# Sorted-pairs expert kernel: six more tiles brought back by products, gathers ahead of scatters, weights on y, x and b3 summed early

## The chip, the cores and the metric

The kernel runs on one core of a Trainium2 chip. The core has a matrix engine (PE, with its weight loads shown as PEld), a vector engine (DVE), a scalar engine (ACT), GpSimd (POOL), and SP, which here only issues transfers; all of them run their own instruction streams and meet at semaphores. Sixteen DMA engines move data between HBM and the core's memory (SBUF); PE writes to the accumulator memory (PSUM). The metric is device time in microseconds. Before the change it is 103.24 us, the median of three runs (102.84 to 106.5).

## The reference

Two layers over x of 2 x 512 tokens with 128 channels. The first is a mixture of eight experts, each token using two; the second a rotation, which is one 128 x 128 matrix on the channels.

```python
var = mean(x * x, axis=-1)
gate = (rms_w * x * rsqrt(var + 1e-6)) @ wg_W + wg_b + (cond @ gg_W + gg_b)
gate_w = softmax(gate)                       # 8 experts
topk_w, topk_i = top_k(gate_w, 2)            # cw: the two weights, 0 elsewhere
h1 = relu(x @ W1[e] + b1[e])                 # 128 -> 256
h2 = relu(h1 @ W2[e] + b2[e])                # 256 -> 256
out_e = h2 @ W3[e] + b3[e]                   # 256 -> 128
x = x + sum over e of cw[e] * out_e
x = x + rotate(x)                            # the same as x @ (I + R)
```

## The kernel before

There are 2048 (token, expert) pairs. The kernel sorts them by expert into 23 tiles of 128 rows, each of one expert; `TILES = (PAIRS + E * (P - 1)) // P`. Everything is written out by hand in program order for each engine, with a semaphore for each dependency; nothing is reordered.

*Head.* SP loads x (transposed, and by token), the small operands (`sm`, which holds the identity, the q vectors and the ranks), the biases and b3. PE runs nine products of zeros as a warm-up (L633), then the gate (L638). DVE sums squares, POOL makes `rinv` (L355), DVE makes the logits and, in a chain of small steps, the two experts of each token (`chosen`), their ranks by PE (L646), the ends of each expert's stretch of tiles (`ends`, L530), and each pair's slot. Sixteen one-hots `in_row` (L550) on DVE and `in_tile` (ACT L416) give by products (L656) the row of the pairs tensor that stands in each slot: `pair_row`, and from it `token_row` (L557). DVE then makes `expert_i`, the expert of each tile (L559 to L562), which SP reads to load that tile's weights. PE makes the bias columns of each tile (L663), then the b3 part: cw is transposed (L666), copied by ACT (L418, behind `in_tile`), and multiplied into the accumulators `acc` (L672), which hold the output sums, transposed, for both batches. The last products of the head (L675) bring the weights cw to the slots of the last three tiles (`cw_place`).

*Tiles.* For each tile j, POOL gathers 128 rows of x by an indirect transfer (L384), PE transposes them (`turn`, L682), ACT copies them out, and three layers follow on PE (`layer1` L690, `layer2` L700, `layer3` L710), with the two halves of h evicted by ACT (L434) and DVE (L587). PE's order is layer1(j), turn(j+1), layer3(j-1), layer2(j). For the first 20 tiles DVE copies the result to one of four y buffers (L594) and POOL scatters its rows to a scratch tensor `y_dram` in HBM (L390). POOL's order is six gathers, then by turns a scatter and a gather; gather j waits until x buffer j - 6 has been transposed. SP loads each tile's weights, 512 KB, into one of six buffers when layer3(j-6) is done.

*Late tiles.* The last three tiles (`LATE = 3`) are not scattered. ACT and DVE scale their result by `cw_place` in two parts (`y_hi`, `y_lo`) that together keep float32's precision, and PE adds both to `acc` through a one-hot `back` of 128 x 1024 (`bring_back`, L719); DVE makes the three one-hots during tiles 8 to 10 (L603).

*End.* When all scatters have landed, SP loads the scratch tensor back (`y_all`, four loads, L319). DVE weights and adds the two rows of each token and x itself (L618, L621), PE adds them to `acc` by products with the identity (L751), ACT copies the sums out (L466), PE multiplies by I + R (`mix`, L745), and ACT and DVE evict the blocks, which ACT and SP store.

Of the kernel before, what the change touches and what calls it, by code (L numbers as in the profile page):

```python
# [64 lines left out]
LATE = 3  # L65
GATHERS, WEIGHTS, STORES = 6, 6, 4
# [12 lines left out]
def moe_rotate(nc, x, x_t, small, gate_rows, weights, biases, b3, out):  # L79
# [3 lines left out]
    with ctx:  # L83
# [139 lines left out]
        x_rows_in = [sem(f"x_rows_in{i}") for i in range(GATHERS)]  # L223
        y_out = [sem(f"y_out{i}") for i in range(STORES)]
# [69 lines left out]
        def _(sp):  # L294
# [20 lines left out]
            for n in range(STORES):  # L315
                sp.wait_ge(y_out[n], 16 * len(range(n, SCATTERED, STORES)))
# [507 lines left out]
```

## Time and profile before

| | us |
|---|---|
| time, three runs | 102.84, 103.24, 106.5 |
| time of the profiled execution | 103.34 |
| its span, first to last instruction | 101.5 |
| PE busy | 72.7 (72%) |
| POOL busy | 54.4 (54%) |
| DVE busy | 48.1 (47%) |
| ACT busy | 29.7 (29%) |
| POOL's gathers, 23 | 22.4 |
| POOL's scatters, 20 | 20.9 |
| mean granted clock of PE | 0.87 of 2.4 GHz |

The span is cut by engine and by line. An engine's busy share is a mean over stages: the head up to about 31 us, in which DVE, POOL and PE take turns, the tiles up to about 88 us, and the tail. A wait is put down to whatever released it last. "x16" is the number of instructions in a row; a float32 product of 128 columns appears as two of them.

### The profile page before, as it was taken

To read this page: it belongs to the slowest core of one execution; us is meant where nothing else is said; L and a number is where in the kernel's file an instruction comes from. 1 tells how busy PE (TensorE), PEld (TensorE's weight loads), DVE (VectorE), ACT (ScalarE), POOL (GpSimd) and SP (SyncE) were. 2 spreads that over 40 slices of the span, in tenths; PEclk is the share of its full clock that TensorE was granted. 3 is DMA by queue.
4 is the path that set the end of the run, shared out by engine and by line. 5 is a ranking of instruction groups with operands and counts; after the bars stand their busy time and mean duration, and the time that the engine had idled before them with its cause. 6 is when DMAs were issued, how large, how long until landed. Compare 5 with 4: busy or idle time off the path is not lost.

```text
span 101.5 us, 1829 instructions
## 1 busy us (share of the span) xinstructions
PE 72.7 (72%) x529; PEld 63.3 (62%) x530; DVE 48.1 (47%) x159; ACT 29.7 (29%) x85; POOL 54.4 (54%) x79
## 2 busy tenths in 40 slices
PE   6880010809997999978888875877883999967880
PEld 2280010508685999967777775876773999945760
DVE  5572889976000254542347452333342354428920
ACT  3130102000102354643343332333332446320350
POOL 5937771017760037777777787777777776000000
PEclk9995555555555699999999999999999999999999
DMA  2968000003999927988888877499866731076024
GB/s 50 297 208 362 0 0 0 0 3 95 255 303 324 387 61 289 291 255 296 268 254 244 295 250 271 50 271 291 242 209 236 269 57 36 0 229 184 0 80 127
DMA packets 9921, 18.63 MB, mean 183 GB/s; under 512 B 1629, under 2 KB 5919, under 8 KB 9784
## 3 DMA queue, kind: packets, MB, share of 16 engines
q1 hardware_dynamic: 7672, 15.37, 46.1%
q0 software_dynamic: 1408, 2.63, 10.6%
q10 hardware_dynamic: 832, 0.53, 1.8%
q8 instruction: 4, 0.07, 0.3%
q14 instruction: 5, 0.04, 0.2%
HBM read 15.89 MB, written 2.88 MB: 185 GB/s over the span
## 4 chain that ended last, share of the span: by engine, by line
DMA 32%; PE 20%; POOL 14%; DVE 14%; issue 12%; SPq 2%; ACT 2%; POOLq 0%; ACTq 0%; DVEq 0%
DMA x_rows<-x,token_row 20%; POOL y_dram L390 8%; DMA x_tok<-x 5%; DMA y_all<-y_dram 4%; POOL x_rows L384 4%; PE bank L700 4%; PE acc L672 4%; DMA y_dram<-y,pair_row 3%; DVE in_row L550 3%; PE bank L690 3%; PE bank_x L682 2%; PE bank_y L663 2%; PE bank_y L710 2%; POOL rinv L355 2%; PE bank L745 2%
## 5 line engine op out<-in xcount | busy, mean ns | idle before, releaser
L384 POOL DMA_INDIRECT x_rows<-x,token_row x23 | 22.4, 974 | 13.6 <-DVE token_row L557 6.9
L390 POOL DMA_INDIRECT y_dram<-y,pair_row x20 | 20.9, 1047 | 13.0 <-DVE y L594 7.6
L700 PE MATMUL bank<-h,w 128*128 128x128 f32 x184 | 25.3, 282 | 0.0
L587 DVE TENSOR_SCALAR h<-bank,bias_tile 128x128 f32<-128x128 f32 x46 | 16.1, 351 | 18.9 <-PE bank L700 14.8
L434 ACT ACTIVATE h<-bank,bias_tile 128x128 f32<-128x128 f32 x46 | 16.9, 368 | 22.6 <-PE bank L700 19.8
L700 PEld LDWEIGHTS bank<-h,w 128*128 128x128 f32 x184 | 23.3, 198 | 0.4 <-ACT h L434 0.3
L690 PE MATMUL bank<-x_cols,w 128*128 128x128 f32 x92 | 14.7, 283 | 0.4 <-ACT x_cols L426 0.4
L710 PE MATMUL bank_y<-w,h 128*128 128x128 f32 x92 | 14.3, 278 | 0.0
L682 PE MATMUL bank_x<-sm,x_rows 128*128 128x128 f32 x23 | 7.3, 319 | 8.7 <-DMA x_rows<-x,token_row 8.3
L690 PEld LDWEIGHTS bank<-x_cols,w 128*128 128x128 f32 x92 | 12.6, 199 | 0.7 <-ACT x_cols L426 0.7
L594 DVE COPY y<-bank_y 128x128 f32<-128x128 f32 x20 | 5.8, 292 | 14.1 <-PE bank_y L710 12.5
L710 PEld LDWEIGHTS bank_y<-w,h 128*128 128x128 f32 x92 | 12.1, 190 | 0.1
L426 ACT ACTIVATE x_cols<-bank_x 128x128 f32<-128x128 f32 x23 | 6.4, 277 | 16.4 <-PE bank_x L682 16.4
L682 PEld LDWEIGHTS bank_x<-sm,x_rows 128*128 128x128 f32 x23 | 3.3, 146 | 11.2 <-DMA x_rows<-x,token_row 10.9
L656 PE MATMUL bank<-in_tile,in_row 128*128 128x48 bf16 x16 | 2.1, 218 | 4.1 <-DVE in_tile L548 4.1
L646 PE MATMUL bank<-chosen,above 128*128 128x72 bf16 x1 | 0.2, 219 | 6.3 <-DVE chosen L517 6.3
L656 PEld LDWEIGHTS bank<-in_tile,in_row 128*128 128x128 bf16 x16 | 1.4, 106 | 4.8 <-ACT in_tile L416 4.2
L633 PE MATMUL acc<-zero 128*128 128x512 bf16 x9 | 3.7, 590 | 0.9 <-POOL zero L336 0.9
L646 PEld LDWEIGHTS bank<-chosen,above 128*128 128x128 bf16 x1 | 0.1, 103 | 6.4 <-issue 6.4
L672 PEld LDWEIGHTS acc<-cw_rows,b_blocks 64*128 64x128 f32 x16 | 3.5, 327 | 0.8 <-ACT cw_rows L418 0.8
L663 PE MATMUL bank_y<-expert,bias_rows 8*128 8x24 f32 x8 | 2.0, 401 | 2.6 <-DVE expert L565 2.6
L672 PE MATMUL acc<-cw_rows,b_blocks 64*128 64x128 f32 x16 | 3.8, 427 | 0.0
(125 smaller groups left out, 74.6 us busy)
## 6 DMA issues: line engine op xcount, KB each, us to landing
w<-weights SPq DMA_DIRECT2D x23, 512.0 KB, 5.1
y_dram<-y_all SPq DMA_DIRECT2D x1, 1024.0 KB, 3.9
y_all<-y_dram SPq DMA_DIRECT2D x4, 256.0 KB, 3.6
x_tok<-x SPq DMA_DIRECT2D x2, 256.0 KB, 4.6
x_rows<-x,token_row POOLq DMA_INDIRECT x23, 4.7
y_dram<-y,pair_row POOLq DMA_INDIRECT x20, 4.8
xT<-x_t SPq DMA_DIRECT2D x1, 256.0 KB, 3.1
xT<-x_t ACTq DMA_DIRECT2D x1, 256.0 KB, 4.0
```

The costliest lines, as they stand in the source:

```text
L384: nc.gpsimd.indirect_dma_start(x_rows[i][:, :], None, tokens, bass.IndirectOffsetOnAxis(ap=token_row[:, j:j + 1], axis=0)).then_inc(x_rows ...
L390: nc.gpsimd.indirect_dma_start(y_dram, bass.IndirectOffsetOnAxis(ap=pair_row[:, j:j + 1], axis=0), y[i][:, :], None, bounds_check=PAIRS - ...
L426: fn(x_cols[j % 2][:, :], bank_x[:, 0:P], ACT.Copy).then_inc(x_cols_done, 1)
L434: fn(h[j % 2][:, 0, :], ps[0][:, 0:P], ACT.Relu, bias=bias_tile[:, MC * layer, j:j + 1]).then_inc(mine, 1)
L587: ts(h[j % 2][:, 1, :], ps[1][:, 0:P], bias_tile[:, MC * layer + 1, j:j + 1], 0.0, ALU.add, ALU.max).then_inc(mine, 1)
L594: nc.vector.tensor_copy(y[j % STORES][:, :], bank_y[:, 0:H]).then_inc(y_done, 1)
L663: last = mm(bias_ps[:, c * TPAD:(c + 1) * TPAD], bias_rows[:, :, c], expert_01[0:E, :], start=True, stop=True)
L672: mm(acc[c // TB][:, c % TB * P:(c % TB + 1) * P], b3_blocks[:, c, :], cw_rows[:, :], start=False, stop=False)
L682: nc.tensor.transpose(bank_x[:, 0:P], x_rows[j % GATHERS][:, :], ident).then_inc(x_turned, 1)
L690: mm(bank_1[c][:, 0:P], w[j % WEIGHTS][:, W1_AT + c * P:W1_AT + (c + 1) * P], x_cols[j % 2][:, :], start=True, stop=True).then_inc(l1_done, 1)
L700: last = mm(bank_2[m][:, 0:P], w[j % WEIGHTS][:, at:at + P], h1[j % 2][:, c, :], start=c == 0, stop=c == MC - 1)
L710: last = mm(bank_y[:, 0:H], h2[j % 2][:, c, :], w[j % WEIGHTS][:, at:at + H], start=c == 0, stop=c == MC - 1)
```

## The change

- Nine late tiles in the place of three: 14 tiles are scattered, nine brought back by products. The one-hots are made during tiles 0 to 8.
- Every gather has a buffer of its own. POOL issues eight gathers, then after each scatter two gathers; each scatter has a buffer of its own too. There are twelve weight buffers in the place of six; SP loads four weights at once and the others from when gather 0 has landed.
- The weights cw are brought to the slots of all tiles (72 columns a product in the place of 9), and DVE multiplies by them when it evicts y (L595 of the changed kernel). The sum of `y_all` is then a plain addition of two halves, for each batch one, which DVE makes ahead of the last tile's evictions.
- x goes into `acc` by two products with the identity in the head, in the place of two products of zeros; b3 goes into `acc` ahead of the row products. Twelve products of zeros (`KEEP_WARM`) stand ahead of the place products.
- `expert_i` and its one-hot are made on POOL, behind the q steps; `rinv` stands behind six of the q steps.
- At the end both ACT and DVE copy the sums, two blocks each, and the last bring-back closes the sums.

PE's instructions in the head, ahead of tile 0 (`bank_1<-sm,cw` is the transposition of cw, `b_blocks` is b3, `in_row` with `in_tile` the row products, with `cw_value` the place products). Before:

```order
L648 MATMUL bank_1<-chosen,ones 128x8
L656 MATMUL bank_0<-in_tile,in_row 128x48 x16
L663 MATMUL bank_y<-expert,bias_rows 128x24 x4
L666 MATMUL bank_1<-sm,cw 64x128
L668 MATMUL acc<-zero 128x512 x2
L672 MATMUL acc<-cw_rows,b_blocks 128x128 x8
L675 MATMUL bank_0<-cw_value,in_row 128x9 x16
L682 MATMUL bank_x<-sm,x_rows 128x128
```

The same place in the changed kernel:

```order
L657 MATMUL bank_1<-chosen,ones 128x8
L662 MATMUL bank_1<-sm,cw 64x128
L666 MATMUL acc<-cw_rows,b_blocks 128x128 x8
L673 MATMUL bank_0<-in_tile,in_row 128x48 x16
L680 MATMUL bank_y<-expert,bias_rows 128x24 x4
L683 MATMUL bank_x<-zero 128x512 x12
L687 MATMUL bank_1<-cw_value,in_row 128x72 x16
L694 MATMUL bank_x<-sm,x_rows 128x128
```

The transposition of cw and the b3 products have moved ahead of the row products, whose result the gathers need.

POOL's instructions from the end of the q steps on, before:

```order
L378 TENSOR_TENSOR mix<-rot,sm 128x128
L384 DMA x_rows<-x,token_row 128x128 x6
L390 DMA y_dram<-y,pair_row 2048x128
L384 DMA x_rows<-x,token_row 128x128
L390 DMA y_dram<-y,pair_row 2048x128
```

The same place in the changed kernel:

```order
L380 TENSOR_TENSOR mix<-rot,sm 128x128
L385 TENSOR_SCALAR past<-column,ends 128x24 x8
L387 TENSOR_TENSOR past<-past 128x96
L388 TENSOR_TENSOR past<-past 128x48
L389 TENSOR_TENSOR expert_f<-past 128x24
L390 TENSOR_SCALAR expert_i<-expert_f 128x24
L393 TENSOR_SCALAR expert<-expert_i,row 128x24
L396 DMA x_rows<-x,token_row 128x128 x8
L401 DMA y_dram<-y,pair_row 2048x128
L396 DMA x_rows<-x,token_row 128x128 x2
L401 DMA y_dram<-y,pair_row 2048x128
```

The steps for the experts came to POOL, and two gathers stand between one scatter and the next; after the eighth scatter, six follow without a gather.

DVE's instructions at the end of the tiles in the changed kernel (L590 evicts a half of h, L599 makes y_lo, L620 adds the halves of `y_all`):

```order
L599 SCALAR_TENSOR_TENSOR y_lo<-bank_y,cw_place,y_hi 128x128
L590 TENSOR_SCALAR h_1<-bank_1,bias_tile 128x128
L620 TENSOR_TENSOR y_sum<-y_all 128x512 x2
L590 TENSOR_SCALAR h_0<-bank_1,bias_tile 128x128
L599 SCALAR_TENSOR_TENSOR y_lo<-bank_y,cw_place,y_hi 128x128
```

The two additions, which wait for the loads of `y_all`, stand ahead of the last tile's evictions and of tile 21's y_lo.

The core of the diff:

```diff
-LATE = 3
-GATHERS, WEIGHTS, STORES = 6, 6, 4
+LATE = 9
+AHEAD = 8
+WEIGHTS = 12
+KEEP_WARM = 12
...
-                elif j >= 2:
+                elif j == 4:
 
                     sp.wait_ge(x_rows_in[0], 16)
...
-            pool.wait_ge(ms_done, 1)
-            tt(rinv[:, :], ms[:, :], minus_half[:, :], ALU.pow).then_inc(rinv_done, 1)
...
+            pool.wait_ge(ms_done, 1)
+            tt(rinv[:, :], ms[:, :], minus_half[:, :], ALU.pow).then_inc(rinv_done, 1)
...
+            pool.wait_ge(ends_done, 1)
+            for e in range(E):
+                nc.gpsimd.tensor_scalar(past[:, e, :], column[:, 0:TPAD], ends[:, e:e + 1], None, ALU.is_ge).then_inc(past_done, 1)
+            pool.wait_ge(past_done, E)
+            then(tt(past[:, 0:4, :], past[:, 0:4, :], past[:, 4:8, :], ALU.add))
+            then(tt(past[:, 0:2, :], past[:, 0:2, :], past[:, 2:4, :], ALU.add))
+            then(tt(expert_f[:, :], past[:, 0, :], past[:, 1, :], ALU.add))
+            nc.gpsimd.tensor_scalar(expert_i[:, :], expert_f[:, :], float(E - 1), None, ALU.min).then_inc(expert_done, 1)
+            pool.wait_ge(expert_done, 1)
+
+            nc.gpsimd.tensor_scalar(expert_01[:, :], expert_i[:, :], row[:, 0:1], None, ALU.is_equal).then_inc(expert_01_done, 1)
...
-            for j in range(GATHERS):
+            for j in range(AHEAD):
                 gather(j)
             pool.wait_ge(y_zero_out, 16)
-            for j in range(TILES):
-                if j < SCATTERED:
-                    store(j)
-                if j + GATHERS < TILES:
-                    gather(j + GATHERS)
+
+            for j in range(SCATTERED):
+                store(j)
+                for g in range(AHEAD + 2 * j, min(AHEAD + 2 * j + 2, TILES)):
+                    gather(g)
...
+            dve.wait_ge(norm_step, 3)
+            tt(cw[:, :, :], prob[:, :, :], chosen[:, 0:T, :], ALU.mult).then_inc(cw_done, 1)
...
-                    if j >= STORES:
-                        dve.wait_ge(y_out[j % STORES], 16 * (j // STORES))
-                    nc.vector.tensor_copy(y[j % STORES][:, :], bank_y[:, 0:H]).then_inc(y_done, 1)
+                    ts(y[j][:, :], bank_y[:, 0:H], cw_place[:, j:j + 1], None, ALU.mult).then_inc(y_done, 1)
...
+            way_back(0)
             dve.wait_ge(bias_done, 1)
+            dve.wait_ge(cw_place_done, 1)
             for j in range(TILES):
                 hidden(j, 0)
                 if j >= 1:
                     y_copy(j - 1)
                 hidden(j, 1)
-                if 8 <= j < 8 + LATE:
-                    way_back(j - 8)
+                if 1 <= j < LATE:
+                    way_back(j)
+                if j == TILES - 2:
+                    for b in range(B):
+                        dve.wait_ge(y_in[b], 16 * K)
+                        at = slice(b * TB, (b + 1) * TB)
+                        tt(y_sum[:, at, :], y_all[:, 0, at, :], y_all[:, 1, at, :], ALU.add).then_inc(y_sum_done, 1)
...
+            pe.wait_ge(small_in, 16)
+            for b in range(B):
+                mm(acc[b][:, :], ident, xT[:, b, :], start=True, stop=False)
...
+            pe.wait_ge(cw_done, 1)
+            nc.tensor.transpose(cwT_ps, cw[:, :, :].rearrange("p t e -> p (t e)"), ident).then_inc(cwT_done, 1)
+            pe.wait_ge(cw_rows_done, 1)
+            pe.wait_ge(b3_in, 16 * T)
+            for c in range(T):
+                mm(acc[c // TB][:, c % TB * P:(c % TB + 1) * P], b3_blocks[:, c, :], cw_rows[:, :], start=False, stop=False)
...
+            for n in range(KEEP_WARM):
+                mm(bank_x[:, :], zeros, zero[:, :].to_broadcast([P, S]), start=True, stop=True)
...
                 i = j - SCATTERED
+                last = [None] * B
+                pe.wait_ge(back_done, i + 1)
+                pe.wait_ge(y_hi_done, i + 1)
+                for b in range(B):
+                    mm(acc[b][:, :], y_hi[i][:, :], back[i][:, b * S:(b + 1) * S], start=False, stop=False)
                 pe.wait_ge(y_done, j + 1)
-                pe.wait_ge(back_done, i + 1)
                 for b in range(B):
-                    for part in (y_hi, y_lo):
-                        mm(acc[b][:, :], part[i][:, :], back[i][:, b * S:(b + 1) * S], start=False, stop=False)
-
-            pe.wait_ge(cw_place_done, 1)
+                    last[b] = mm(acc[b][:, :], y_lo[i][:, :], back[i][:, b * S:(b + 1) * S], start=False, stop=j == TILES - 1)
+                return last
...
+            def add_scattered(b):
+                pe.wait_ge(y_sum_done, b + 1)
+                for c in range(TB):
+                    mm(acc[b][:, c * P:(c + 1) * P], y_sum[:, b * TB + c, :], ident, start=False, stop=False)
...
-            bring_back(TILES - 1)
+            for b in range(B):
+                add_scattered(b)
+            for last in bring_back(TILES - 1):
+                last.then_inc(sum_done, 1)
```

## Rows read from the trace of the kernel before

**Rows 1.** Page, part 4: share of the span by line on the chain.

```profile
DMA x_rows<-x,token_row 20%; POOL y_dram L390 8%; DMA x_tok<-x 5%; DMA y_all<-y_dram 4%; POOL x_rows L384 4%; PE bank L700 4%; PE acc L672 4%; DMA y_dram<-y,pair_row 3%; DVE in_row L550 3%; PE bank L690 3%; PE bank_x L682 2%; PE bank_y L663 2%; PE bank_y L710 2%; POOL rinv L355 2%; PE bank L745 2%
```

**Rows 2.** Timeline of PE in full tiles: start us, length us, engine, line, operation [idle <-releaser].

```profile
38.61 0.61 PE L690 MATMUL bank<-x_cols,w 128*128 128x128 f32 x4
...
40.51 0.61 PE L690 MATMUL bank<-x_cols,w 128*128 128x128 f32 x4
```

**Rows 3.** Timeline of POOL: the first scatter, a later gather and scatter.

```profile
37.20 1.01 POOL L390 DMA_INDIRECT y_dram<-y,pair_row  x1 [7.26 <-DVE y L594]
...
43.72 0.98 POOL L384 DMA_INDIRECT x_rows<-x,token_row  x1 [0.30 <-issue]
45.00 1.01 POOL L390 DMA_INDIRECT y_dram<-y,pair_row  x1 [0.30 <-issue]
```

**Rows 4.** Timeline of the head (columns as in rows 2); answer on tile sm.

```profile
2.69 0.36 SPq L299 DMA_DIRECT2D sm<-small  x1
...
8.08 1.68 POOL L355 TENSOR_TENSOR rinv<-ms,minus_half 128x8 f32<-128x8 f32 x1 [2.14 <-DVE ms L498]
...
11.12 0.70 POOL L365 TENSOR_TENSOR q_norm<-q_sum,minus_half 128x2 f32<-128x2 f32 x1
...
17.07 0.61 ACT L416 ACTIVATE in_tile<-in_tile,row 128x384 bf16<-128x384 f32 x1 [5.92 <-DVE in_tile L541]
...
18.26 2.13 PE L656 MATMUL bank<-in_tile,in_row 128*128 128x48 bf16 x16 [4.15 <-DVE in_tile L548]
...
22.57 1.11 POOL L384 DMA_INDIRECT x_rows<-x,token_row  x1 [6.92 <-DVE token_row L557]
...
26.20 3.78 PE L672 MATMUL acc<-cw_rows,b_blocks 64*128 64x128 f32 x16
...
DMA to landing us min/median/max: 4.5/4.5/4.5
```

**Rows 5.** Timeline of PE: the opening warm-up, then the last work before the tiles.

```profile
0.89 3.69 PE L633 MATMUL acc<-zero 128*128 128x512 bf16 x9 [0.89 <-POOL zero L336]
...
23.04 2.03 PE L663 MATMUL bank_y<-expert,bias_rows 8*128 8x24 f32 x8 [2.65 <-DVE expert L565]
...
29.91 0.59 PE L675 MATMUL bank<-cw_value,in_row 128*128 128x9 bf16 x16
...
30.77 0.47 PE L682 MATMUL bank_x<-sm,x_rows 128*128 128x128 f32 x1 [0.26 <-DVE cw_place L579]
...
34.80 0.63 PE L690 MATMUL bank<-x_cols,w 128*128 128x128 f32 x4
```

**Rows 6.** Busy time by stretch: us, PE, PEld, DVE, ACT, POOL, PEclk, DMA share, GB/s.

```profile
34.00:35.00 1.00, 1.00 (x7) 1.00 (x7) 0.00 (x0) 0.37 (x1) 0.00 (x0) 0.59 1.01 393
```

**Rows 7.** Timeline of PE: from the first bring-back to the end of its cover.

```profile
87.03 0.48 PE L719 MATMUL acc<-back,y_hi 128*128 128x512 f32 x1
...
88.03 1.05 PE L700 MATMUL bank<-h,w 128*128 128x128 f32 x8
```

**Rows 8.** Timeline of DVE and POOL around one one-hot of 1024 columns.

```profile
55.22 0.74 DVE L603 TENSOR_SCALAR back<-column,token_row 128x1024 fp32r<-128x1024 f32 x1
55.42 1.42 POOL L390 DMA_INDIRECT y_dram<-y,pair_row  x1 [0.30 <-issue]
```

**Rows 9.** Chain of waits in order of time: last scatter in flight, last read of it.

```profile
84.67 3.46 DMA y_dram<-y,pair_row
...
89.74 4.38 DMA y_all<-y_dram
```

**Rows 10.** Timeline of the tail: final products on PE, last eviction on DVE.

```profile
97.62 1.16 PE L745 MATMUL bank<-mix,x1T 128*128 128x128 f32 x8 [0.29 <-ACT x1T L466]
...
98.81 0.42 DVE L625 COPY out_sb<-bank 128x256 f32<-128x256 f32 x1 [1.02 <-PE bank L745]
```

**Rows 11.** Stretch of the tiles (columns as in rows 6); landing of the gathers (L384).

```profile
45.00:56.00 11.00, 8.49 (x68) 7.74 (x68) 5.22 (x15) 4.16 (x13) 8.56 (x9) 1.00 0.87 271
...
DMA to landing us min/median/max: 3.1/4.7/6.8
```

More of the change, by code:

```diff
@@ L163, in moe_rotate @@
         w = [sb(f"w{i}", [P, W_COLS]) for i in range(WEIGHTS)]
-        x_rows = [sb(f"x_rows{i}", [P, H]) for i in range(GATHERS)]
+        x_rows = [sb(f"x_rows{i}", [P, H]) for i in range(TILES)]
         x_cols = [sb(f"x_cols{i}", [P, P]) for i in range(2)]
@@ L222, in moe_rotate @@
         w_in = [sem(f"w_in{i}") for i in range(WEIGHTS)]
-        x_rows_in = [sem(f"x_rows_in{i}") for i in range(GATHERS)]
-        y_out = [sem(f"y_out{i}") for i in range(STORES)]
+        x_rows_in = [sem(f"x_rows_in{i}") for i in range(TILES)]
+        y_out = sem("y_out")
         y_in = [sem(f"y_in{i}") for i in range(B)]
@@ L277, in moe_rotate @@
         sum_done = sem("sum_done")
-        x1_done = sem("x1_done")
-        x1T_done = sem("x1T_done")
-        fin_done = sem("fin_done")
+        y_sum_done = sem("y_sum_done")
+        x1T_act = sem("x1T_act")
+        x1T_dve = sem("x1T_dve")
+        fin_done = [sem(f"fin_done{n}") for n in range(4)]
         out_act = sem("out_act")
@@ L314, in _ @@
                 sp.dma_start(w[j % WEIGHTS][:, :], weights[bass.ds(e, 1), :, :]).then_inc(w_in[j % WEIGHTS], 16)
[L315 to L316 removed]
+            sp.wait_ge(y_out, 16 * SCATTERED)
             for b in range(B):
@@ L462, in _ @@
             y_high(TILES - 1)
-            for n, c in enumerate(BLOCKS):
-                act.wait_ge(sum_done, n // 2 + 1)
-                fn(x1T[:, c:c + 2, :], acc[c // TB][:, c % TB * P:(c % TB + 2) * P], ACT.Copy).then_inc(x1T_done, 1)
-                if n == 1:
-                    finish_out(0)
-                    finish_store(0)
-            finish_out(2)
-            finish_store(2)
+            for n in (0, 1):
+                c = BLOCKS[n]
+                act.wait_ge(sum_done, 1)
+                fn(x1T[:, c:c + 2, :], acc[0][:, c * P:(c + 2) * P], ACT.Copy).then_inc(x1T_act, 1)
+            finish_out(0)
+            finish_store(0)
+            finish_out(1)
+            finish_store(1)
         @block.vector
@@ L529, in _ @@
             then(reduce(count[:, :], full[:, :, :], AX.X, ALU.add))
-            then(nc.vector.tensor_tensor_scan(ends[:, :], count[:, :], zeros8[:, :], 0.0, ALU.add, ALU.add))
+            nc.vector.tensor_tensor_scan(ends[:, :], count[:, :], zeros8[:, :], 0.0, ALU.add, ALU.add).then_inc(ends_done, 1)
+            dve.wait_ge(ends_done, 1)
             then(tt(base[:, :], ends[:, :], count[:, :], ALU.subtract))
@@ L557, in _ @@
             ts(token_row[:, :], pair_row[:, :], T * P - 1, None, ALU.bitwise_and).then_inc(rows_ready, 2)
-            then(tt(past[:, :, :], ends[:, :].unsqueeze(1).to_broadcast([P, TPAD, E]),
-                    column[:, 0:TPAD].unsqueeze(2).to_broadcast([P, TPAD, E]), ALU.is_le))
-            then(reduce(expert_f[:, :], past[:, :, :], AX.X, ALU.add))
-            ts(expert_i[:, :], expert_f[:, :], float(E - 1), None, ALU.min).then_inc(expert_done, 1)
-            dve.wait_ge(expert_done, 1)
-            ts(expert_01[:, :], expert_i[:, :], row[:, 0:1], None, ALU.is_equal).then_inc(expert_01_done, 1)
-            tt(cw[:, :, :], prob[:, :, :], chosen[:, 0:T, :], ALU.mult).then_inc(cw_done, 1)
             flat_cw = cw_pair[:, :, :].rearrange("p k t -> p (k t)")
@@ L664, in _ @@
             last.then_inc(bias_ps_done, 1)
-            pe.wait_ge(cw_done, 1)
-            nc.tensor.transpose(cwT_ps, cw[:, :, :].rearrange("p t e -> p (t e)"), ident).then_inc(cwT_done, 1)
-            for b in range(B):
-                mm(acc[b][:, :], zeros, zero[:, :].to_broadcast([P, S]), start=True, stop=False)
-            pe.wait_ge(cw_rows_done, 1)
-            pe.wait_ge(b3_in, 16 * T)
-            for c in range(T):
-                mm(acc[c // TB][:, c % TB * P:(c % TB + 1) * P], b3_blocks[:, c, :], cw_rows[:, :], start=False, stop=False)
+            for n in range(KEEP_WARM):
+                mm(bank_x[:, :], zeros, zero[:, :].to_broadcast([P, S]), start=True, stop=True)
             pe.wait_ge(cw_value_done, 3)
```

82 lines of the change are left out of this document (32 added, 50 removed).

## The prediction

> **What bounds the kernel now.** I read the chain of waits first. Of the span of 101.5 us, 20% is gathered rows of x in flight, 8% scatters on POOL and 4% gathers on POOL [rows 1]: through the tiles, PE works at the pace at which POOL issues indirect transfers. What PE can do alone is seen where gathers lie ready: one tile starts 1.90 us after the other [rows 2]. POOL issues a gather and a scatter per tile; a gather takes it 0.98 us and a scatter 1.01 us, each with 0.30 us of issue ahead, 2.59 us a tile [rows 3]. So some 0.7 us a tile is POOL's over 16 tiles, 11 us in all. At the end come 3.46 us of the last scatter in flight and then the loads of y_all, the last taking 4.38 us [rows 9], before DVE adds and PE turns the sums. The head, up to tile 0 at 30.77 [rows 5], is one chain of small DVE steps.
>
> **The change, in the order of time.** I work the times out against the profiled execution: 101.5 us of span, 103.34 us of time, so 1.84 us lie around the span. The median of three runs is 103.24, practically the same.
>
> *Head up to the first gather.* (a) POOL now does six small steps on q before rinv. They wait for sm, which lands 4.5 us after 2.69, at 7.2; the six took from 9.76, where rinv ended, to 11.12, 1.36 us. So rinv starts at 8.6, not 8.08 [rows 4]: +0.5, on the path of the logits. (b) cw on DVE moves ahead of the counts: one 128x64 step, +0.2. (c) The b3 products move on PE from behind the row products to ahead of them. They need cw_rows, which ACT copies only after in_tile. in_tile ended at 17.68; with (a) and (b) at 18.4; the copy is a third as wide as that 0.61 us step, 0.3 us with its wait (an estimate). Then the b3 products take 3.78 us, to 22.5, and only then come the 16 row products, which ended at 20.39 and were paced by DVE [rows 4]. Now their inputs lie ready: 16 products of 9 columns took 0.59 us [rows 5], 16 of 48 columns paced by DVE 2.13 us; between these I take 0.9, near the lower, as nothing paces them. End 23.4: 3.0 us later than before. The first gather moves from 22.57 to 25.6 (24.8 to 26.8).
>
> *Weights.* expert_i is now made on POOL behind the q steps and ends near 20, so the weight loads start about 3 us earlier; nothing waits for the first of them in either kernel.
>
> *PE up to tile 0.* Bias products 2.03 us, to 25.4. Twelve warm products: nine took 3.69 us, 0.41 each [rows 5], so 4.9 us, to 30.3. Place products, now 72 columns wide: 0.59 us is the lower bound, 2.13 us the upper; I take 1.0. Tile 0's transpose at 31.4, 0.6 us later than before. Its gather landed by then (25.6 and 4.7, the median flight, 6.8 at most [rows 11]). The two products that put x into acc have 1024 columns in all, as many as the eight of the b3 group, so 3.8 us from sm's 7.2 to 11.0; PE has nothing else before the experts are chosen, a dozen DVE steps after rinv. So 0; without that cover up to 3.8.
>
> *Clock.* Before, the granted clock rose from 1.2 to 2.4 GHz inside the stretch 34 to 35 [rows 6], after PE had been at work nearly without a gap since 23.04. Now PE is at work since 18.8, so I take full clock from about tile 0 on. From tile 0's transpose to the next tile's first product took 4.0 us at the low clock [rows 5]; PE's share, about two thirds, halves: 2.7 us. Tile 1 starts at 34.1, 0.7 us earlier. If the clock rises no earlier than before, 35.4.
>
> *The tiles.* A scatter less for six tiles and two gathers for each scatter: POOL stays ahead with gathers. Eight gathers end at 25.6 + 8 x 1.28 = 35.8. The first scatter started 2.4 us after tile 1's first product [rows 3, 5], now 36.5. Then 1.31 + 2 x 1.28 = 3.87 us bring two gathers, while PE takes 3.81 us for two tiles. The gather of tile 8 is issued at 37.8 and lands by 42.5; PE wants it at 34.1 + 6 x 1.90 + 0.5 = 46.0. The lead of 3.5 us hardly shrinks, and grows when tiles get longer, so the waits for gathers vanish. Tile 22 would start at 34.1 + 21 x 1.90 = 74.0. Each of the late tiles puts four 512-column products into PE, 1.00 us [rows 7]; six of them stand ahead of tile 22's start: 80.0. The one-hots of 0.74 us [rows 8] now stand on DVE in tiles 1 to 8 between two evictions that PE needs; beside 1.9 us of PE the three evictions and one one-hot just fit; 0.05 us a tile, an estimate: 80.4. The scaled eviction in place of the copy of y has DVE's idle time as its cover, 0.
>
> *PE's end without any further wait.* A tile's 17 passes take 1.90 us, 0.11 each, so four are 0.45. Tile 22 itself 1.9, its layer 3 0.45, bring-backs of tiles 20, 21 and 22 3.0, the eight products with y_sum (16 passes; 8 took 1.16 us with their latency [rows 10]) 1.8: 7.1, so 87.5.
>
> *The scattered sums.* DVE must add y_all ahead of tile 22's evictions. POOL: seven rounds of 3.87 from 36.5 are 63.6; scatter 7 and the last gather 2.6; five more scatters 6.55; the last starts at 72.7. On top comes what a one-hot costs POOL: the scatter beside one took 1.42 instead of 1.01 us [rows 8], 0.4 us; the other two one-hots stood beside less, so I take 0.25 for each of eight, 2.0 (0 to 3.3): 74.7. It lands 3.46 us later at 78.2, and the last load of y_all, 5.99 us after the landing before (88.13 to 94.12 [rows 9]), at 84.2. The second addition, 512 columns, I price between 0.42 (256 columns [rows 10]) and 0.84 us, 0.7: 84.9. DVE stood ready for it from 81.0. So this is the new wait: behind it on DVE stand tile 22's first eviction, tile 21's y_lo and tile 22's second, and PE waits for each. From 84.9: eviction 0.4 (that of 256 columns took 0.42), half of layer 2 0.45, bring-back 21 1.0, layer 3 0.45, sums 1.8, bring-back 22 1.0: PE ends at 90.0 instead of 87.5.
>
> The Trainium skill, GPSIMD Engine Reference, section Key points, says that GpSimd shares its SBUF interfaces with VectorE and contends with two-port VectorE instructions; the trace agrees for the scatter of 1.42 us. Read as a full hold it makes the rival below with the 101.0 us.
>
> *Tail.* Copies of the sums run on ACT and DVE side by side, DVE's two 0.25 + 0.84; PE's products then end some 2.6 us after PE's last sum, DVE's last eviction 0.5 later, and from its end (99.23 [rows 10]) to the span's end were 2.3 us: 5.4. Span 90.0 + 5.4 = 95.4, **time 97.2 us**, 6% below the median.
>
> **Rivals.**
> 1. *The scatters are in time* (chance 0.17). If the one-hots cost POOL nothing, y_all lands 2 us earlier, and a later PE hides the rest: 87.5 + 5.4 + 1.84 = 94.7. For: most POOL transfers took the same 1.0 us. Against: the 1.42.
> 2. *A full hold* (0.06). Each one-hot keeps POOL for its 0.74 us: eight make 5.9 instead of 2.0, the sums are 3.9 us later: 101.0. Against: 0.4 was the most seen.
> 3. *The transfers become the bound* (0.15). Between 45 and 56 the DMA engines were already busy 0.87 [rows 11], with PE waiting. Faster tiles ask for the same bytes in less time: at 0.87 x 2.59 = 2.25 us of transfer for a tile's weights, gather and scatter, ten early tiles take 2.25 instead of 1.9, 3.5 us more: 100.7. For: that share. Against: twelve weight buffers start the loads 3 us earlier and run ahead, and nine tiles scatter nothing.
> 4. *Slower: gathers behind a queue of weights* (0.06). Once gather 0 lands, eight loads of 512 KB, 4.2 MB, are queued at once. At 311 GB/s (271 over 0.87 [rows 11]) that is 13.5 us. If gathers had to wait for what was queued before them, gather 4 would land near 45, and tile 4 wants it at 38.4: 6.6 us lost there, and about 3 more as later gathers follow at that pace: some 106.5. It decides the sign only if the flight of a gather grows above some 12 us; against it stand at most 6.8 us with four loads queued. The Trainium skill, DMA: Bandwidth & Descriptors, section Queues, rings and completion order, has each engine take turns between queues; by that rule gathers pass, and the trace agrees with its 6.8.
>
> **How the numbers follow.** Forecast 97.2 with chance 0.50; its own range 95 to 99.5 from the bounds of the first gather (0.8 down, 1.2 up), the clock (1.3 up) and the one-hots (2.0 down, 1.3 up). Rivals 0.17, 0.06, 0.15, 0.06; 0.06 for something I don't see. The range of 8 in 10 takes in rivals 1 to 3: 94.0 to 101.2. Two per cent, about what can be told from no change, is 101.2 and 105.3. Faster by more: forecast, rival 1, and most of 2, 3 and the rest, 0.85. Within: 0.10. Slower: most of rival 4 and a little of the rest, 0.05.
>
> **What would show it.** Right: first gather at 25 to 27 and the row products behind b3; PE's waits for gathers under 2 us in all; tiles 1.9 to 2.0 us apart; a wait of DVE for y_all of 2 to 4 us ahead of tile 22's evictions, and PE idle there. Rival 1: that wait under 1 us. Rivals 2 and 3: scatters of over 1.4 us throughout, or waits for weights or gathers in tiles 4 to 14. Rival 4: gathers of over 12 us in flight. The prediction fails if the tiles aren't paced by PE, or if the clock falls again while PE waits for y_all.

## The result, and the profile after

The changed kernel took **95.41 us** (median of 4 runs, 94.6 to 96.17) against 103.46 of the kernel before on the same chip: ratio 0.921, 95% interval 0.912 to 0.931. Forecast were 97.2, with 94.0 to 101.2 as the range. The profiled execution took 95.61, so 1.81 us lie around its span of 93.8. Where two medians stand below, as 95.41/95.20 would for the changed kernel, the second leaves out the executions that took over 1.5% more than the fastest of the same kernel, as all ratios and intervals do.

Page of the changed kernel: span, two engines of part 1, the granted clock in 40 slices, the chain by line.

```profile
span 93.8 us, 1897 instructions
...
PE 79.6 (85%) x568; PEld 67.9 (72%) x568; DVE 49.8 (53%) x149; ACT 30.7 (33%) x89; POOL 54.4 (58%) x86
...
PEclk9995795555569999999999999999999999999999
...
POOL y_dram L401 13%; POOL x_rows L396 9%; DMA x_rows<-x,token_row 6%; DMA y_all<-y_dram 6%; DMA sm<-small 5%; PE acc L666 4%; DMA y_dram<-y,pair_row 2%; PE bank L768 2%; PE bank L712 2%; PE acc L740 2%; POOL rinv L366 2%; SPq L322 1%; POOLq L85 1%; PE bank L702 1%; PE acc L731 1%
```

Gathers in flight were 20% of the chain [rows 1] and are 6%. The waits say more. Waits of PE from 30 to 50 us: engine, line, releaser, us in total, times, longest:

```profile
PE bank_x L694 <- DMA x_rows<-x,token_row: 1.3, 1, 1.3
```

That is tile 0, and no later tile waits for a gather. POOL still leads the chain because the chain that ended last goes through the last scatter and the load of y_all; PE stood idle for that only 0.44 us.

Timeline of the head (start us, length us, engine, line, operation [idle <-releaser]):

```profile
8.47 1.68 POOL L366 TENSOR_TENSOR rinv<-ms,minus_half 128x8 f32<-128x8 f32 x1
...
18.39 3.78 PE L666 MATMUL acc<-cw_rows,b_blocks 64*128 64x128 f32 x16 [2.89 <-ACT cw_rows L429]
22.10 0.82 PE L673 MATMUL bank<-in_tile,in_row 128*128 128x48 bf16 x16
22.85 2.05 PE L680 MATMUL bank_y<-expert,bias_rows 8*128 8x24 f32 x8
24.84 4.16 PE L683 MATMUL bank_x<-zero 128*128 128x512 bf16 x12
28.83 0.68 PE L687 MATMUL bank<-cw_value,in_row 128*128 128x72 bf16 x16
30.77 0.30 PE L694 MATMUL bank_x<-sm,x_rows 128*128 128x128 f32 x1 [1.26 <-DMA x_rows<-x,token_row]
...
24.58 1.13 POOL L396 DMA_INDIRECT x_rows<-x,token_row  x1 [3.30 <-DVE token_row L569]
```

The first gather is issued 2.0 us later than before [rows 4], since the row products stand behind b3. It reaches PE 6.2 us after its issue began, so tile 0 starts at 30.77, where it started before [rows 5]. The clock is what the head gained: it rose inside 27 to 28, and the first product of tile 1 came at 33.51 instead of 34.80 [rows 5]. That microsecond (us, PE, PEld, DVE, ACT, POOL, PEclk, DMA share, GB/s; a PEclk of 1.00 is 2.4 GHz, granted in the next):

```profile
27.00:28.00 1.00, 1.00 (x5) 0.39 (x4) 0.00 (x0) 0.00 (x0) 0.69 (x2) 0.67 1.12 299
```

A tile with a one-hot, on PE and DVE:

```profile
37.48 0.61 PE L702 MATMUL bank<-x_cols,w 128*128 128x128 f32 x4
...
39.56 0.61 PE L702 MATMUL bank<-x_cols,w 128*128 128x128 f32 x4
...
37.68 0.35 DVE L590 TENSOR_SCALAR h<-bank,bias_tile 128x128 f32<-128x128 f32 x1 [0.55 <-PE bank L712]
37.95 0.74 DVE L604 TENSOR_SCALAR back<-column,token_row 128x1024 fp32r<-128x1024 f32 x1
38.61 0.34 DVE L590 TENSOR_SCALAR h<-bank,bias_tile 128x128 f32<-128x128 f32 x1
```

The eight tiles behind a one-hot come 2.08 us apart instead of 1.90: the next tile's first-layer eviction (38.61) starts only when the one-hot ends. POOL feels the one-hot too; its scatters at the start of a round:

```profile
35.96 1.55 POOL L401 DMA_INDIRECT y_dram<-y,pair_row  x1 [0.95 <-DVE y L595]
...
40.37 1.29 POOL L401 DMA_INDIRECT y_dram<-y,pair_row  x1 [0.30 <-issue]
```

Timeline of the end (SP's loads, DVE, PE):

```profile
75.61 2.03 SPq L322 DMA_DIRECT2D y_all<-y_dram  x4
...
82.44 0.69 DVE L620 TENSOR_TENSOR y_sum<-y_all 128x512 f32<-128x512 f32 x1 [0.82 <-DMA y_all<-y_dram]
83.05 0.34 DVE L590 TENSOR_SCALAR h<-bank,bias_tile 128x128 f32<-128x128 f32 x1
...
83.44 0.71 PE L712 MATMUL bank<-h,w 128*128 128x128 f32 x4 [0.44 <-DVE h L590]
...
85.37 1.95 PE L740 MATMUL acc<-sm,y_sum 128*128 128x128 f32 x16
87.07 0.71 PE L731 MATMUL acc<-back,y_hi 128*128 128x512 f32 x2
87.61 0.63 PE L734 MATMUL acc<-back,y_lo 128*128 128x512 f32 x2
```

Chain of waits of the changed kernel: the last scatter in flight, the last load of y_all in flight:

```profile
73.45 2.14 DMA y_dram<-y,pair_row
...
77.13 5.28 DMA y_all<-y_dram
```

Three lines of the kernel before, PE from tile 22's start, give the other side of the sum:

```profile
86.10 0.61 PE L690 MATMUL bank<-x_cols,w 128*128 128x128 f32 x4
...
92.18 0.40 PE L719 MATMUL acc<-back,y_lo 128*128 128x512 f32 x1
92.86 0.68 PE L751 MATMUL acc<-sm,x 128*128 128x128 f32 x4 [0.28 <-DVE x L621]
```

**Where 7.7 us of span went.** To tile 1: 1.29. From there to tile 22's start, 51.30 before and 46.95 now (80.46): 4.35. From tile 22's start to the last bring-back's end, 6.48 and 7.78: 1.30 lost: 16 products with y_sum (1.70) and the wait of 0.44 stand there now, while PE's wait of 0.91 for the last y_lo has gone. From that end (92.58, 88.24) to the span's end, 8.92 and 5.56: 3.36, as the additions on DVE and their four groups of products no longer stand behind it; no run tried that part alone. 1.29 + 4.35 - 1.30 + 3.36 = 7.7.

### The profile page after: what moved, and what is told of

The parts are those of the page before. It is cut to its first block, busy times and chain, and to the rows that moved or that the text cites. A ratio compares the mean times of both kernels' runs of the same rounds, so it can differ in the third digit from the quotient of the medians.

```text
span 93.8 us, 1897 instructions
## 1 busy us (share of the span) xinstructions
PE 79.6 (85%) x568; PEld 67.9 (72%) x568; DVE 49.8 (53%) x149; ACT 30.7 (33%) x89; POOL 54.4 (58%) x86
## 4 chain that ended last, share of the span: by engine, by line
POOL 26%; issue 21%; DMA 19%; PE 15%; DVE 9%; SPq 3%; ACT 2%; POOLq 1%; DVEq 0%; ACTq 0%
POOL y_dram L401 13%; POOL x_rows L396 9%; DMA x_rows<-x,token_row 6%; DMA y_all<-y_dram 6%; DMA sm<-small 5%; PE acc L666 4%; DMA y_dram<-y,pair_row 2%; PE bank L768 2%; PE bank L712 2%; PE acc L740 2%; POOL rinv L366 2%; SPq L322 1%; POOLq L85 1%; PE bank L702 1%; PE acc L731 1%
## 5 line engine op out<-in xcount | busy, mean ns | idle before, releaser
L712 PE MATMUL bank<-h,w 128*128 128x128 f32 x184 | 26.0, 280 | 0.7 <-DVE h L590 0.4
L590 DVE TENSOR_SCALAR h<-bank,bias_tile 128x128 f32<-128x128 f32 x46 | 16.1, 350 | 18.4 <-PE bank L712 15.2
L401 POOL DMA_INDIRECT y_dram<-y,pair_row x14 | 15.4, 1100 | 4.9 <-issue 4.0
L702 PE MATMUL bank<-x_cols,w 128*128 128x128 f32 x92 | 14.1, 276 | 0.4 <-ACT x_cols L437 0.4
L694 PE MATMUL bank_x<-sm,x_rows 128*128 128x128 f32 x23 | 6.3, 274 | 1.3 <-DMA x_rows<-x,token_row 1.3
L604 DVE TENSOR_SCALAR back<-column,token_row 128x1024 fp32r<-128x1024 f32 x9 | 6.7, 744 | 0.0
L599 DVE SCALAR_TENSOR_TENSOR y_lo<-bank_y,cw_place,y_hi 128x128 fp32r<-128x128 f32 x9 | 3.2, 350 | 6.3 <-ACT y_hi L459 6.3
L731 PE MATMUL acc<-back,y_hi 128*128 128x512 f32 x18 | 6.4, 434 | 0.0
L734 PE MATMUL acc<-back,y_lo 128*128 128x512 f32 x18 | 5.7, 397 | 0.0
L595 DVE TENSOR_SCALAR y<-bank_y,cw_place 128x128 f32<-128x128 f32 x14 | 4.8, 346 | 1.3 <-PE bank_y L722 1.3
L459 ACT ACTIVATE y_hi<-bank_y,cw_place 128x128 fp32r<-128x128 f32 x9 | 3.3, 368 | 2.9 <-PE bank_y L722 2.9
```

What stands on the lines that cost most here:

```text
L401: nc.gpsimd.indirect_dma_start(y_dram, bass.IndirectOffsetOnAxis(ap=pair_row[:, j:j + 1], axis=0), y[j][:, :], None, bounds_check=PAIRS - ...
L590: ts(h[j % 2][:, 1, :], ps[1][:, 0:P], bias_tile[:, MC * layer + 1, j:j + 1], 0.0, ALU.add, ALU.max).then_inc(mine, 1)
L604: ts(back[i][:, :], column[:, :], token_row[:, SCATTERED + i:SCATTERED + i + 1], None, ALU.is_equal).then_inc(back_done, 1)
L694: nc.tensor.transpose(bank_x[:, 0:P], x_rows[j][:, :], ident).then_inc(x_turned, 1)
L702: mm(bank_1[c][:, 0:P], w[j % WEIGHTS][:, W1_AT + c * P:W1_AT + (c + 1) * P], x_cols[j % 2][:, :], start=True, stop=True).then_inc(l1_done, 1)
L712: last = mm(bank_2[m][:, 0:P], w[j % WEIGHTS][:, at:at + P], h1[j % 2][:, c, :], start=c == 0, stop=c == MC - 1)
```

## The experiments

Each is the changed kernel with the edit shown. Times are medians, ratios are against the kernel before, and 0.921 (0.912 to 0.931) is the changed kernel's own.

**Are both parts needed, the late tiles and the order of the gathers?**

```
# late3
-LATE = 9
+LATE = 3
# alternate
-AHEAD = 8
+AHEAD = 6
-                for g in range(AHEAD + 2 * j, min(AHEAD + 2 * j + 2, TILES)):
-                    gather(g)
+                if AHEAD + j < TILES:
+                    gather(AHEAD + j)
+            for g in range(AHEAD + SCATTERED, TILES):
+                gather(g)
```

> The changed kernel with three late tiles in the place of nine; the gathers stay ahead, two behind each scatter. Theory A (the gain needs both parts: gathers ahead free PE, but six fewer scatters let POOL end in time): POOL's scatters 14 to 19 follow at 1.3 us each, the last starts at 73.5 + 6 x 1.3 = 81.3, y_all lands 2.2 + 6.8 us later at 90.2, DVE stands before tile 22's evictions from about 75.5 to 90, and from the second sum's end to the span's end are 10.7 us as in the changed kernel: span 101.5, time about 103.3, all of the gain gone, though PE has 5.6 us less to do. Theory B (the gain is the gathers ahead): 96 to 97, within 1.5 us of the changed kernel.

102.48, ratio 0.987 (0.976 to 0.997): theory A. Its tiles are fast (tile 22 starts at 73.50), and the end pays for it. Timeline of late3:

```profile
81.98 2.03 SPq L322 DMA_DIRECT2D y_all<-y_dram  x4
...
88.45 1.22 PE L712 MATMUL bank<-h,w 128*128 128x128 f32 x4 [12.41 <-DVE h L590]
```

Twenty scatters end on POOL only at 81; DVE waits 11.65 us for y_all, PE 12.41 for DVE. A's terms were off both ways: the second addition began at 87.44, not 90.2, and from its end to the span's end were 12.57 us, not 10.7, with the granted clock at half from 80 to 93. The late tiles are what takes scatters off POOL.

> The changed kernel with POOL's order of before: six gathers, then a gather behind each scatter by turns; nine late tiles and all else as changed. Theory A (a transfer pair of 2.6 us a tile paces PE until the scatters end): PE waits for gathers again in tiles 7 to 20, some 0.5 us each; tile 20's gather comes behind scatter 13 and lands near 77, when PE could start it at 74.8; with tile 22 some 2.5 us later, and the scatters themselves done no later than 72, time 97.5 to 98.5. Theory B (the six scatters less are the gain): no more than 0.5 us over the changed kernel, 95.4 to 95.9.

104.17/104.09, ratio 1.008 (1.003 to 1.012): the direction is A's, but 6 us more were lost than A said. (The execution profiled took 105.33.) POOL and the waits of PE in alternate:

```profile
36.66 1.55 POOL L401 DMA_INDIRECT y_dram<-y,pair_row  x1 [3.92 <-DVE y L597]
38.51 1.00 POOL L396 DMA_INDIRECT x_rows<-x,token_row  x1 [0.30 <-issue]
...
PE bank_x L696 <- DMA x_rows<-x,token_row: 9.4, 8, 2.2
```

POOL has issued six gathers by 32.8, idles 3.92 us for the first y, and issues gather 6 at 38.51, behind scatter 0, where the changed kernel issues it at 32.81; tile 6 wants it at 42.9 and gets it at 44.18. In this execution the clock fell too: 0.59 and 0.56 were granted in 48 to 50 and 50 to 52, behind a wait of 2.19 us for a gather. So the lead might be the cause. Nine gathers ahead, the rest as in alternate:

```
# alternate9, against alternate
-AHEAD = 6
+AHEAD = 9
```

> One gather behind each scatter, as in the run called alternate, but with nine gathers ahead of the first scatter instead of six. Theory A (alternate lost because its lead was too short: gather 6+j is issued behind scatter j, which waits for y of tile j; from there to the turn of tile 6+j are some 3.5 tiles, 6.6 us, and the scatter 1.3, the gather 1.3 and its flight of 5.2 take more): with three tiles more of lead the waits for gathers in tiles 6 and 7 are gone, what is left is the pair's pace of 2.6 us against a tile of 1.9 to 2.1, which makes the last gathers late by 0 to 2 us: 95.5 to 97.5. Rival B (early gathers fly long beside the weights' queue, and each alternation costs GpSimd more than its instructions): waits in tiles 9 to 15 of 3 us and more, 99 to 104.

96.66/95.93, ratio 0.930 (0.916 to 0.944): theory A. (The execution profiled took 97.58.) Its waits of PE for gathers:

```profile
PE bank_x L696 <- DMA x_rows<-x,token_row: 1.0, 2, 0.7
```

One gather for each scatter costs little by itself; a lead of six costs some 8 us (104.09 against 95.93). In the changed kernel eight gathers stand ahead of the first scatter and the lead grows with every scatter.

**Do the twelve weight buffers matter?**

```
# weights6
-WEIGHTS = 12
+WEIGHTS = 6
```

> The changed kernel with six weight buffers in the place of twelve. Theory A (PE bounds the tiles and weights come early enough with six): each load is issued some 9.5 us before its tile and took 8.4 us with twelve queued, less with fewer, so within 0.5 us of the changed kernel. Theory B (the transfers are near their limit, share 1.03 between 41 and 57, and only the early loads hide it): weights late in tiles 6 to 14, 0.3 us a tile or more, 98 or above.

94.81, ratio 0.910 (0.902 to 0.918): theory A, the six buffers cost nothing. Windows of 41 to 49 us, first of the changed kernel (us, PE, PEld, DVE, ACT, POOL, PEclk, DMA share, GB/s):

```profile
41.00:49.00 8.00, 8.00 (x68) 7.61 (x67) 5.81 (x17) 3.91 (x12) 6.17 (x7) 1.00 1.03 404
```

then of weights6:

```profile
41.00:49.00 8.00, 8.00 (x68) 7.59 (x67) 5.81 (x17) 3.68 (x12) 6.17 (x7) 1.00 0.93 316
```

PE is full in both. With twelve buffers the DMA engines are merely busy earlier.

**What do the one-hots cost, and where?**

```
# one_onehot (leaves out eight of the nine one-hots); bring_back waits for back_done 1 and reads back[0] in every late tile
-                if 1 <= j < LATE:
-                    way_back(j)
# onehot_gap
-                hidden(j, 1)
                 if 1 <= j < LATE:
                     way_back(j)
+                hidden(j, 1)
```

> The changed kernel with one one-hot in the place of nine, used for all late tiles (it leaves out the other eight, so eight tiles' rows are added to the wrong tokens). Theory A (a one-hot on DVE costs PE 0.17 us a tile and POOL up to 0.5 us): tiles 1 to 8 start 1.90 us apart instead of 2.08, tile 22 starts 1.4 us earlier, all scatters take 1.0 us, the last starts 1.4 us earlier, the end 1.4 us earlier: 94.0. Theory B (the tiles 1 to 8 are slowed by the transfers, which are saturated there, and the scatters by DMA, not by DVE): same spacing of 2.08, 95.4.

93.9, ratio 0.904 (0.896 to 0.912): theory A, tiles 1.90 apart from the start, tile 22 at 79.22, 1.24 earlier.

> The one-hot of each of tiles 1 to 8 stands ahead of the second layer's half on VectorE, behind the y eviction, instead of behind the second layer's half; the nine late tiles stay. Theory A (the 0.18 us that each of these tiles takes beyond 1.90 is the one-hot standing ahead of the next tile's first-layer half on VectorE): tiles 1 to 8 come 1.90 to 1.95 apart, L1(22) at 79.1 to 79.5, 94.0 to 94.4. Rival B (VectorE is full in these tiles: 0.35 x 3 + 0.74 of 1.90 us and what lies between; wherever the one-hot stands, something behind it is late): tiles 2.05 to 2.3 apart, 95.4 to 97.

94.48, ratio 0.920 (0.908 to 0.932): the tiles say A. From tile 0 to tile 9 it takes 17.47 us, the changed kernel 18.50. Timeline of onehot_gap:

```profile
37.46 0.35 DVE L595 TENSOR_SCALAR y<-bank_y,cw_place 128x128 f32<-128x128 f32 x1 [0.21 <-PE bank_y L722]
37.73 0.74 DVE L604 TENSOR_SCALAR back<-column,token_row 128x1024 fp32r<-128x1024 f32 x1
38.39 0.77 DVE L590 TENSOR_SCALAR h<-bank,bias_tile 128x128 f32<-128x128 f32 x2
```

The same 0.74 us now stand where DVE waited for PE. Tile 22 came at 80.19, not the 79.1 to 79.5 expected: gather 0 reached PE at 31.62, 0.85 later, and took most of the gain back in that execution. The ratio alone doesn't separate the two kernels; the pace of the tiles does.

**Is the head idle where the new products stand?**

```
# nowarm
-KEEP_WARM = 12
+KEEP_WARM = 0
# b3_behind (KEEP_WARM = 3): from ahead of the row products to behind the bias products
# b3_tail (KEEP_WARM = 12): to behind add_scattered
             for c in range(T):
                 mm(acc[c // TB][:, c % TB * P:(c % TB + 1) * P], b3_blocks[:, c, :], cw_rows[:, :], start=False, stop=False)
# x_tail: in the head, and behind add_scattered
-                mm(acc[b][:, :], ident, xT[:, b, :], start=True, stop=False)
+                mm(acc[b][:, :], zeros, zero[:, :].to_broadcast([P, S]), start=True, stop=False)
...
+            for b in range(B):
+                mm(acc[b][:, :], ident, xT[:, b, :], start=False, stop=False)
```

> KEEP_WARM = 0: the 12 products between the bias products and the place products are gone, nothing else. Theory A (those products buy only the clock): turn(0) still starts at 30.8, since it waits for gather 0; the granted clock, which was full from 28 on, is at its lower level when tile 0 begins and rises some 4 us after the engine's steady work has begun, so two tiles run at a lower clock, 0.5 to 1.0 us more for each: 96.4 to 97.5, L1(22) at 81.4 to 82.5. Rival B (the first tiles wait for gathers anyway, and the clock has risen by the time it matters): within 0.5 of 95.4, L1(22) within 0.4 of 80.5.

98.06/97.26: theory A. turn(0) starts at 30.86, PE having waited 3.51 us for gather 0, and all of 24 to 36 runs at half the full clock. Windows of nowarm (columns as above):

```profile
28.00:30.00 2.00, 0.00 (x0) 0.00 (x0) 0.28 (x1) 0.00 (x0) 1.39 (x3) 0.50 0.74 281
...
34.00:36.00 2.00, 2.00 (x12) 2.00 (x11) 0.35 (x1) 0.73 (x2) 0.64 (x1) 0.50 0.93 272
```

Tile 22 starts at 82.75, 2.3 us later and a little behind A's upper end. Products with zeros that no result uses are worth that.

> The eight b3 products (3.78 us) stand behind the bias products instead of ahead of the row products, and take the place of nine of the 12 keep-warm products (3 stay). Theory A (they are what held the row products, and with them the first gather): row products at 18.3 to 18.6, first gather at 22.4 to 23.0 instead of 24.58, turn(0) at 28.6 to 29.4 instead of 30.77, and all behind it earlier by as much: 93.3 to 94.2. Rival B (expert_i on GpSimd, at 20.39, and the row products at the lower clock hold the gathers): first gather not before 24.0, 95.0 to 95.6. Rival C (the clock rises later because the engine's work lies otherwise): first gather early, but tiles 0 to 2 at the lower clock, 94.5 to 96.

94.59/93.66, ratio 0.907 (0.895 to 0.919): A for the cause, C for part of the size. The first gather is issued at 22.80, 1.78 earlier, and turn(0) starts at 29.21, 1.56 earlier; but the clock rose only inside 30 to 32 (0.75 there), so tile 1 starts 1.10 earlier.

> The eight b3 products stand at the program's end, behind the additions of the scattered rows, instead of in the head; the 12 keep-warm products stay. Theory A (b3 in the head is not free: it holds the first gather by 1.7 us, and tile 0 waits for that gather): first gather at 22.4 to 23.0, turn(0) at 28.6 to 29.8 (held by the gather's flight or by the place products, not by b3), 1.0 to 2.0 us earlier; at the end the 16 products at the full clock cost 1.9 to 2.0 us on TensorE's path: 95.0 to 96.5, no worse than the changed kernel by more than 1. Rival B (the head has idle time for b3, so nothing is gained there): turn(0) at 30.5 to 31.0 and 97.2 to 97.6.

95.63, ratio 0.928 (0.919 to 0.936): theory A. Timeline of b3_tail:

```profile
29.21 0.30 PE L691 MATMUL bank_x<-sm,x_rows 128*128 128x128 f32 x1
...
83.44 1.95 PE L737 MATMUL acc<-sm,y_sum 128*128 128x128 f32 x16
85.32 2.05 PE L759 MATMUL acc<-cw_rows,b_blocks 64*128 64x128 f32 x16
```

turn(0) 1.56 us earlier, 2.05 more at the end, the time unchanged: for b3 the head was not idle. (The first gather came at 23.53, 1.05 earlier but behind A's 23.0; the row products started 0.73 later here than in b3_behind.)

> The two products that put x into acc stand at the program's end, behind the additions of the scattered rows, instead of in the head (two products with zeros open acc there in their place). They took 3.66 us in the head, at the lower clock, so some 1.85 at the full one. Theory A (the place in the head is idle: nothing waits for x there, unlike b3): first gather and tile 0 unmoved (24.4 to 24.9, 30.4 to 31.2), the end 1.8 to 1.95 later: 97.0 to 97.6. Rival B (the products in the head cost as much there as at the end, as with b3): first gather 1 us or more earlier, 95.2 to 96.2.

96.37/95.88, ratio 0.936 (0.916 to 0.955): the time doesn't decide, as the second median lies in B's range and the interval takes in A's. The head tells them apart: the first gather is issued at 24.52, unmoved, so nothing waited for x there (A). The end, timeline of x_tail:

```profile
83.93 1.95 PE L740 MATMUL acc<-sm,y_sum 128*128 128x128 f32 x16
85.71 1.88 PE L761 MATMUL acc<-xT,sm 128*128 128x512 f32 x4
```

From the start of L740 to the last bring-back's end are 4.60 us, 1.73 more than in the changed kernel. Part of it didn't show in the time because gather 0 reached PE at 29.92 in that execution.

**The wait for y_all, and all that gained together**

```
# ysum_late
-                if j == TILES - 2:
+                if j == TILES - 1:
# all_four: onehot_gap, ysum_late, b3_behind, and on POOL ahead of the q steps instead of among them
             pool.wait_ge(ms_done, 1)
             tt(rinv[:, :], ms[:, :], minus_half[:, :], ALU.pow).then_inc(rinv_done, 1)
```

> VectorE adds the two planes of scattered rows one tile later, behind the second layer's half of the last tile instead of the last but one. Theory A (VectorE stands 0.82 us in the queue for the second load of y_all, and y of tile 21, layer 3 of tile 22 and the end stand behind it): that wait is gone, and PE's work ends 0.4 to 0.8 us earlier: 94.6 to 95.0. Rival B (the additions then stand ahead of the last y and the x1T evictions, and the wait only moves): 95.2 to 96.2.

94.59, ratio 0.919 (0.912 to 0.926). The trace shows A: DVE has no wait for y_all, and from tile 22's start to the last bring-back's end it takes 7.06 us instead of 7.78. The ratio cannot show 0.7 us.

> Four edits at once: b3 products behind the bias products with three keep-warm products, each one-hot ahead of the second layer's half, the additions of the scattered planes one tile later, and rinv on GpSimd ahead of the six q steps. If the gains measured alone add (one-hot 1.1 us of tile time, b3 0.8 to 1.6, rinv 0.4, additions 0.4 to 0.8): 91.5 to 92.8, L1(0) at 29.5 to 29.9, L1(22) at 77.5 to 78.3. Rival (gather 0's flight, 4.3 to 6.7 us in these runs, and the place products at the lower clock take what rinv and b3 give; scatters pushed against the end take what the tiles give): 93.2 to 94.5.

**93.46**/92.47 (92.26 to 94.67, 6 runs), ratio 0.897 (0.888 to 0.906), below the changed kernel's interval: it is faster than both. The first median lies in the rival's range, the second where the gains add, so the time leaves the two open; the execution profiled took 92.47. Timeline of all_four:

```profile
18.64 2.33 PE L669 MATMUL bank<-in_tile,in_row 128*128 128x48 bf16 x16 [3.59 <-DVE in_tile L561]
21.43 2.03 PE L676 MATMUL bank_y<-expert,bias_rows 8*128 8x24 f32 x8 [0.47 <-POOL expert L393]
23.39 3.78 PE L681 MATMUL acc<-cw_rows,b_blocks 64*128 64x128 f32 x16
...
28.36 1.17 PE L687 MATMUL bank<-cw_value,in_row 128*128 128x72 bf16 x16
29.33 0.46 PE L694 MATMUL bank_x<-sm,x_rows 128*128 128x128 f32 x1
```

Now PE itself holds tile 0, at the lower clock to the end of this chain, and the first gather (22.77) is where b3_behind had it. rinv started 0.09 us after ms ended instead of 0.42 in b3_behind, but ms ended 0.26 later than there. Tile 0's first layer began at 30.16 and tile 22's at 78.38, just behind the 29.9 and 78.3 of gains that add. The tiles and the end kept their gains: from tile 0 to tile 22 48.22 us instead of 49.02, and no wait for y_all.

## Why the prediction was right, and where it wasn't

The time lies inside the range and on the side forecast, 1.8 us below the forecast itself and 0.7 above rival 1's 94.7. Rival 1's sign came, a wait of DVE under 1 us. Its reason held only in small part: the one-hots cost POOL 1.5 us, not nothing and not 2.0; most of the early y_all came about in another way.

- **POOL bounds the tiles, and the two edits free them: right.** No wait for a gather behind tile 0; 1.90 us for a tile without extras. late3 shows that the scatters had to go, alternate and alternate9 that gathers need their lead; pairs of gathers as such were not needed.
- **First gather 3.0 us later: 2.0.** The mechanism held (b3_behind removes the delay), the parts were each somewhat large: rinv 0.39 later instead of 0.5, b3 done at about 22.1 instead of 22.5, row products 0.82 instead of 0.9, and from their end to the gather 1.66 us where before were 2.18.
- **Tile 0 held by PE's own chain, 31.4: wrong cause, nearly the right time, by luck.** PE was done at 29.51; gather 0 was still in flight. The forecast set the median flight of 4.7 us against the gather; the first one took 5.4 to 6.8 us from the start of its issue to tile 0 in all runs in which PE waited for it.
- **Clock: right in what it gave, but earlier.** Full from 28, not from tile 0 on, and 2.74 us from tile 0's transpose to tile 1 where 2.7 were worked out. nowarm shows that it hung on the twelve products.
- **One-hots on PE, 0.05 us a tile: 0.18.** The term most undersized, 1.4 us over eight tiles instead of 0.4. I counted DVE's busy time in a tile and not which eviction stands behind the one-hot; onehot_gap has the same work and the old pace. Tile 22 came at 80.46, forecast 80.4, because tile 1 was 0.6 early and a bring-back took 0.93 instead of 1.00, six times: errors that cancelled by luck.
- **One-hots on POOL, 2.0 us: 1.5.** From the first scatter to the last were 37.49 us, in one_onehot 36.02. The scatters beside a one-hot took 1.28 to 1.55 instead of 1.0 us; nowhere was as much as 0.74 added, which a full hold would add. The Trainium skill, GPSIMD Engine Reference, section Key points, has GpSimd contend with VectorE for the SBUF interfaces that they share; the trace agrees, but shows no full hold.
- **A wait of 2 to 4 us for y_all: 0.82, and 0.44 on PE.** This is the step that missed; here rival 1 was right. The last scatter started at 73.45, not 74.7 (the first came 0.5 earlier and the one-hots took 0.5 less), and was in flight 2.14 us, not 3.46; the loads took 0.8 more than forecast. From the addition's end to PE's end the 5.1 us forecast were measured (83.13, 88.24). Those 1.8 us are the whole difference between forecast and profile; the rest adds up to 0.2 the other way.
- **Rivals 3 and 4 fell.** The DMA engines were at 1.03 of their time from 41 to 57 and no tile waited. No gather of the changed kernel took over 6.7 us from issue to landing. But the eight loads were never queued all at once, as rival 4 had it: SP issued them from 31.37 on, 1.1 us or more apart, and a load landed after 8.4 us (median). The Trainium skill, DMA: Bandwidth & Descriptors, section Queues, rings and completion order, has the queues served in turn; the trace agrees with its 6.7. The first load went out 1.9 us earlier than before (21.71, 23.58), not 3, and nothing waited for it.

## What to carry to other kernels

Count for each instruction put into a loop which instruction stands behind it on its engine and who waits for that, not only whether the engine has time: the same one-hot cost 0.18 us a tile in one place and some 0.03 in the other. "Idle" time of an engine is free only for work whose inputs are there while it idles: x was, b3 was not, and stood in front of the chain that feeds the first gather. A prefetch has to lead by the wait for its trigger, its issue and its flight together; three more transfers ahead of the loop were worth some 8 us.

## What the runs showed of the hardware

- The granted clock can fall again behind the head. Windows of alternate9 (columns as above):

```profile
30.00:32.00 2.00, 1.07 (x18) 0.69 (x16) 0.89 (x2) 0.15 (x1) 1.64 (x2) 1.00 0.45 143
32.00:34.00 2.00, 1.54 (x9) 1.33 (x10) 0.35 (x1) 0.67 (x3) 1.46 (x2) 0.86 0.45 107
34.00:36.00 2.00, 2.00 (x11) 2.00 (x11) 0.35 (x1) 0.71 (x2) 1.62 (x2) 0.50 0.97 309
```

  PE had waited around tile 0, and the next two tiles ran in large part at 1.2 GHz, 5.59 us from tile 0 to tile 2 instead of 3.97. The changed kernel was busy no more in 30 to 32 (0.86 us) and kept 2.4 GHz. In alternate it fell inside 48 to 52, and in late3 it was at half from 80 to 93, after PE had begun its wait of 12.41 us. Which executions it strikes stays open.
- A 128x1024 one-hot of 0.74 us on DVE lengthened an indirect transfer's issue on POOL beside it by 0.3 to 0.5 us in the changed kernel (1.28 to 1.55 us instead of 1.0).
- The first gather's flight varied by 1.2 us between kernels with the same head ahead of it, counted from its issue to tile 0 (5.58 us in late3, 6.75 in onehot_gap). Why was not tried.
